# Index preparation of graph 1 by chain over 99 partitions in a GNN and mixture-of-experts kernel

**Profiler page.** One profiled execution on the slowest core, in us unless ns is written; L12 is line 12 of the kernel. 1 busy time (PEld: TensorE's weight loads), 2 busy tenths in 40 slices (PEclk: granted clock), 3 DMA queues, 4 the chain that ended last, 5 costly groups with the idle time before them and its releaser, 6 DMA issues. The chain is left out here.

```text
span 2740.5 us, 25470 instructions
## 1 busy us (share of the span) xinstructions
PE 1771.3 (65%) x7322; PEld 1382.7 (50%) x7322; DVE 1931.3 (70%) x3693; ACT 653.7 (24%) x1403; POOL 1755.4 (64%) x1787
## 2 busy tenths in 40 slices
PE   3631530547555454666663596999999999995226
PEld 2420210435444343334343575888888888884215
DVE  7787896999978788777675545666566656666628
ACT  6710000313332222223232431111111211110013
POOL 0000677777777777777734777777777777777560
PEclk9865775768777676878885588999999999997557
DMA  5120304657666566577657531122222222125426
GB/s 164 41 29 17 95 8 128 229 174 237 237 236 211 194 211 200 174 238 237 211 185 237 153 85 27 47 59 53 46 52 47 54 47 64 35 66 180 143 71 254
DMA packets 154185, 354.77 MB, mean 129 GB/s; under 512 B 55510, under 2 KB 96518, under 8 KB 144406
## 3 DMA queue, kind: packets, MB, share of 16 engines
q1 hardware_dynamic: 68303, 196.54, 20.1%
q0 software_dynamic: 69936, 121.07, 18.4%
q10 hardware_dynamic: 15866, 36.29, 3.4%
HBM read 181.01 MB, written 172.19 MB: 129 GB/s over the span
## 5 line engine op out<-in xcount | busy, mean ns | idle before, releaser
L622 POOL DMA_INDIRECT at_ring<-table,e_col x768 | 735.8, 958 | 234.1 <-issue 232.9
L2100 POOL DMA_INDIRECT at_ring<-table,at_idx x693 | 681.0, 983 | 211.1 <-issue 210.5
L2192 PE MATMUL at_psS<-at_ring,at_hot 128*128 128x260 f32 x1584 | 439.0, 441 | 93.1 <-DVEq L2298 85.8
L2192 PEld LDWEIGHTS at_psS<-at_ring,at_hot 128*128 128x128 f32 x1584 | 321.6, 219 | 202.1 <-issue 80.6
L1524 PE MATMUL ffn_psH<-xnT,ffn_space 128*128 (+1 forms) x896 | 362.5, 548 | 0.3 <-ACT ffn_space L1586 0.3
L1537 PE MATMUL ffn_psY<-ffn_space 128*128 128x256 f32 x1568 | 358.3, 381 | 0.0
L905 DVE SCALAR_TENSOR_TENSOR pick_prod<-const_iota,pick_tile,pick_rows 128x400 f32<-128x400 f16 x246 | 144.0, 627 | 301.0 <-PE pick_rows L877 286.5
L2214 ACT ACTIVATE at_ring<-at_psS 128x520 f32<-128x520 f32 (+1 forms) x432 | 237.7, 567 | 453.1 <-PE at_psS L2192 453.1
L1537 PEld LDWEIGHTS ffn_psY<-ffn_space 128*128 128x128 f32 x1568 | 299.8, 191 | 58.9 <-issue 17.8
L1524 PEld LDWEIGHTS ffn_psH<-xnT,ffn_space 128*128 128x128 f32 x896 | 268.5, 312 | 47.5 <-issue 2.4
L1586 ACT ACTIVATE ffn_space<-ffn_psH,ffn_b 128x448 f32<-128x448 f32 x224 | 129.7, 630 | 666.6 <-PE ffn_psH L1524 666.6
(11 more groups left out here) (407 smaller groups left out, 2509.4 us busy)
## 6 DMA issues: line engine op xcount, KB each, us to landing
at_sums<-at_ring SPq DMA_DIRECT2D x72, 1452.0 KB, 6.0
products<-ffn_space ACTq DMA_DIRECT2D x28, 512.0 KB, 2.6
at_ring<-table,e_col POOLq DMA_INDIRECT x867, 2.4
at_sums<-at_ring SPq DMA_DIRECT2D x16, 768.0 KB, 3.3
late_space<-products SPq DMA_DIRECT2D x24, 512.0 KB, 7.1
at_ring<-table,at_idx POOLq DMA_INDIRECT x693, 2.8
products<-ffn_space ACTq DMA_DIRECT2D x28, 384.0 KB
late_space<-products SPq DMA_DIRECT2D x24, 384.0 KB, 8.4
```

Of the source, the lines that this page charges most:

```text
L622: g.indirect_dma_start(self.ring[z][:, k, 0:TW], None, self.table, bass.IndirectOffsetOnAxis(ap=self.runs.col[:, u * U + k:u * U + k + 1], ...
L2100: g.indirect_dma_start(self.ring[z][:, k, 0:self.TW], None, self.table, bass.IndirectOffsetOnAxis(ap=self.idx[:, z, k:k + 1], axis=0)).the ...
L2192: last = pe.matmul(self.psS[at % 2][:, k - lo, 0:TW], self.hot[:, b, k, :], rows[:, b * self.SUB + k, 0:TW], start=True, stop=True)
```

**Timings so far.**

| what | value |
|---|---|
| time, median of 3 (lowest, highest) | 2744.31 us (2742.25, 2746.22) |
| profiled execution: its time, its span | 2742.6 us, 2740.5 us |
| busy share of the span: PE, DVE, POOL, ACT | 65%, 70%, 64%, 24% |
| preparation begins, first gather of the stage | 270.5 us, 287.65 us |
| 24 transposes of the columns (PE) ahead of it | 280.15 us, 5.32 us busy |
| preparation after the ranks (DVE), begin to `s_index` | 375.2 us to 410.5 us |
| 49 start writes (POOL) | 333.5 us to 406.1 us |
| `seeds` read from DRAM, issued to landed | 410.6 us to 423.8 us |
| 12 scans of `fill_runs` (DVE) | 424.1 us to 450.2 us |
| `units` stored, issued to landed | 450.3 us to 464.7 us |
| first gather into the third slot | 465.43 us |
| granted TensorE clock, 275 to 466 us, and after 1460 us | 0.68, 0.87 |

**Computes.**

```python
x = x + gnn(layernorm(x), stack([src, dst]), W, a_l, a_r)     # block 1: graph attention, 4 heads of 64
x = x + ffn(layernorm(x), ..., edge_index)                    # block 2: gates from a second graph, 4 experts

def gnn(x, edge, W, a_l, a_r):
    h = (x @ W).reshape(N, H, F)
    h_l, h_r = (a_l * h).sum(-1), (a_r * h).sum(-1)
    row, col = edge
    e = leaky_relu(h_l[row] + h_r[col], 0.2)
    m = segment_max(e, row)
    ex = exp(e - m[row])
    att = ex / maximum(segment_sum(ex, row)[row], 1e-16)
    return segment_sum(att[:, :, None] * h[col], row).reshape(N, H * F)
```

**Patch.** The preparation (but for the ranks) goes over 99 partitions with one chain of 1016 edges each, not over 33 partitions with three chains each. `newrun` and `endrun` are made by chain and copied to the layout by group by six SyncE transfers. The copy of the codes by chain (`by_chain`) is no longer loaded or decoded apart. The first rows are read by one indirect gather, not three. `seeds` is one buffer in `hot`, not three of which two lie in the ring slot, and SyncE releases the third slot after the scans of `fill_runs`, ahead of the stores of `units`.

```diff
-        self.colf = slot[0:WIDE, 0:at].rearrange("p (g m) -> p g m", g=GROUPS)
...
-        homes = [slot[0:WIDE, 0:M * HEADS], slot[0:WIDE, M * HEADS:2 * M * HEADS], spare[0:WIDE, 0:M * HEADS]]
-        self.seeds = [home.rearrange("p (m h) -> p m h", h=HEADS) for home in homes]
+        self.code, self.colf, self.place, self.rowf, self.run_end = [slot[0:CHAINS, i * M:(i + 1) * M] for i in range(5)]
...
+        self.seeds = spare[0:CHAINS, 0:M * HEADS].rearrange("p (m h) -> p m h", h=HEADS)

     def load(self, sp):
-        sp.dma_start(self.code, self.flat[0:x.slots].bitcast(I32).rearrange("(g i m) -> i g m", g=GROUPS, i=WIDE))\
-            .then_inc(self.s_code, 16)
+        for lo, hi in self.SPLIT:                      # (0, 96), (96, CHAINS)
+            sp.dma_start(self.code[lo:hi, :], chains[lo:hi, :]).then_inc(self.s_code, 16)
...
-        for lo, hi in (0, 96), (96, CHAINS):
-            sp.dma_start(self.by_chain[lo:hi, :], chains[lo:hi, :]).then_inc(self.s_chain, 16)

     def fill(self, sp):
+        sp.wait_ge(self.s_new, 1)
+        for by_group, by_chain in (x.newrun, self.newrun), (x.endrun, self.endrun):
+            for g in range(GROUPS):
+                sp.dma_start(by_group[:, g, :], by_chain[g * WIDE:(g + 1) * WIDE, :]).then_inc(self.s_runs, 16)
         sp.wait_ge(self.s_index, 1)
         sp.wait_ge(self.s_set, 16 * x.T)
-        for g in range(GROUPS):
-            sp.dma_start(self.seeds[g], self.by_group(g)).then_inc(self.s_seed, 16)
+        for lo, hi in self.SPLIT:
+            sp.dma_start(self.seeds[lo:hi, :, :], starts[lo:hi, :, :]).then_inc(self.s_seed, 16)
         sp.wait_ge(self.s_filled, 1)
+        sp.wait_ge(self.s_runs, 16 * 2 * GROUPS)
+        for stored in self.att.s_stored[2]:
+            sp.sem_inc(stored, 16)
...                                                    # three stores of units, as before
         sp.wait_ge(self.s_units, 16 * GROUPS)
-        for stored in self.att.s_stored[2]:
-            sp.sem_inc(stored, 16)

     def set_starts(self, g):
-        for n in range(GROUPS):
-            g.indirect_dma_start(self.row0[:, n, :], ...)
+        g.indirect_dma_start(self.row0[:, :], ...)

     def vector(self, v):                               # all on [99, 1016], was [33, 3, 1016]
-        for g in range(GROUPS):
-            q.step(v.tensor_tensor_scan(backwards(rowf[:, g, :]), backwards(x.endrun[:, g, :]), backwards(self.place),
-                                        -BIG, ALU.add, ALU.max))
+        do(v.tensor_tensor_scan(backwards(self.run_end), backwards(self.endrun), backwards(self.place), -BIG, ALU.add, ALU.max))
...
-        v.wait_ge(self.s_chain, 32)
-        chain, chain_i = self.by_chain, self.by_chain.bitcast(I32)
-        do(v.tensor_scalar(chain_i, chain_i, COL_BITS, (1 << ROW_BITS) - 1, ALU.logical_shift_right, ALU.bitwise_and))
-        do(v.tensor_copy(chain, chain_i))

     def fill_runs(self, v):
-        for g in range(GROUPS):
-            for h in range(HEADS):
-                q.step(v.tensor_tensor_scan(self.seeds[g][:, :, h], x.newrun[:, g, :], self.seeds[g][:, :, h], -BIG,
-                                            ALU.add, ALU.max))
+        for h in range(HEADS):
+            q.step(v.tensor_tensor_scan(self.seeds[:, :, h], self.newrun, self.seeds[:, :, h], -BIG, ALU.add, ALU.max))

     def turn_index(self, pe, which, rows):             # 8 transposes of 99 rows, were 24 of 33
```

More of the change, by code:

```diff
@@ L1800, in __init__ @@
         self.newrun, self.endrun = sb("newrun", [WIDE, GROUPS, M], BF16), sb("endrun", [WIDE, GROUPS, M], BF16)
-        self.start_idx, self.row0_idx = sb("start_idx", [P, T], I32), sb("row0_idx", [WIDE, GROUPS], I32)
+        self.start_idx, self.row0_idx = sb("start_idx", [P, T], I32), sb("row0_idx", [CHAINS, 1], I32)
         self.end_idx, self.fix_idx, self.first_row, self.last_row = kept
 class ChainRuns:
+    SPLIT = (0, 96), (96, CHAINS)
     def __init__(self, nc, sems, q, ctx, tag, index, edges, flat, tiles, att, own, own_table, starts, c):
@@ L1819, in __init__ @@
         slot, spare = att.ring[2][:, :, :].rearrange("p u w -> p (u w)"), att.hot[:, :, :, :].rearrange("p b u l -> p (b u l)")
-        at = GROUPS * M
-        self.colf = slot[0:WIDE, 0:at].rearrange("p (g m) -> p g m", g=GROUPS)
[L1822 to L1827, removed]
+        self.code, self.colf, self.place, self.rowf, self.run_end = [slot[0:CHAINS, i * M:(i + 1) * M] for i in range(5)]
+        self.new, at = self.colf, 5 * M
+        self.end = slot[0:CHAINS, at:at + K * P].rearrange("p (k l) -> p k l", l=P)
+        at += K * P
+        self.newrun, self.endrun = [slot[0:CHAINS, at + i * M // 2:at + (i + 1) * M // 2].bitcast(BF16) for i in range(2)]
+        self.tmp = slot[0:CHAINS, at + M:at + M + K]
         self.even, self.prior, self.itmp, self.itmp2 = [spare[:, i * self.J:(i + 1) * self.J].bitcast(I32) for i in range(4)]
-        self.rowf = spare[0:WIDE, 0:GROUPS * M].rearrange("p (g m) -> p g m", g=GROUPS)
-        homes = [slot[0:WIDE, 0:M * HEADS], slot[0:WIDE, M * HEADS:2 * M * HEADS], spare[0:WIDE, 0:M * HEADS]]
-        self.seeds = [home.rearrange("p (m h) -> p m h", h=HEADS) for home in homes]
-        self.row0 = ctx.enter_context(nc.sbuf_tensor(f"{tag}_row0", [WIDE, GROUPS, HEADS], F32))
+        self.seeds = spare[0:CHAINS, 0:M * HEADS].rearrange("p (m h) -> p m h", h=HEADS)
+        self.row0 = ctx.enter_context(nc.sbuf_tensor(f"{tag}_row0", [CHAINS, HEADS], F32))
         self.div = [ctx.enter_context(nc.sbuf_tensor(f"{tag}_div{i}", [P, x.T], F32)) for i in range(4)]
@@ L1837, in __init__ @@
         assert x.T % BATCH == 0
-        self.s_code, self.s_even, self.s_chain, self.s_place = sem("code_in"), sem("even_in"), sem("by_chain_in"), sem("place")
+        self.s_code, self.s_even, self.s_place = sem("code_in"), sem("even_in"), sem("place")
         self.s_colf, self.s_turn, self.s_col, self.s_starts = sem("colf"), sem("index_turned"), sem("col"), sem("starts_found")
@@ L1841, in __init__ @@
         self.s_seed, self.s_filled, self.s_units = sem("seed"), sem("filled"), sem("units")
+        self.s_new, self.s_runs = sem("new_made"), sem("runs_by_group")
     def load(self, sp):
         x = self.index
-        sp.dma_start(self.code, self.flat[0:x.slots].bitcast(I32).rearrange("(g i m) -> i g m", g=GROUPS, i=WIDE))\
-            .then_inc(self.s_code, 16)
+        chains = self.flat[0:x.slots].rearrange("(p m) -> p m", p=CHAINS)
+        for lo, hi in self.SPLIT:
+            sp.dma_start(self.code[lo:hi, :], chains[lo:hi, :]).then_inc(self.s_code, 16)
         codes = self.flat[0:P * self.J].bitcast(I32).rearrange("(p j) -> p j", p=P)
@@ L1850, in load @@
             sp.dma_start(self.prior[lo + 1:hi + 1, :], codes[lo:hi, :]).then_inc(self.s_even, 16)
-        chains = self.flat[0:x.slots].rearrange("(p m) -> p m", p=CHAINS)
-        for lo, hi in (0, 96), (96, CHAINS):
-            sp.dma_start(self.by_chain[lo:hi, :], chains[lo:hi, :]).then_inc(self.s_chain, 16)
-    def by_group(self, g):
-        return self.starts[g * WIDE * self.index.M:(g + 1) * WIDE * self.index.M, :].rearrange("(i m) h -> i m h", i=WIDE)
     def fill(self, sp):
         x = self.index
+        sp.wait_ge(self.s_new, 1)
+        for by_group, by_chain in (x.newrun, self.newrun), (x.endrun, self.endrun):
+            for g in range(GROUPS):
+                sp.dma_start(by_group[:, g, :], by_chain[g * WIDE:(g + 1) * WIDE, :]).then_inc(self.s_runs, 16)
         sp.wait_ge(self.s_index, 1)
         sp.wait_ge(self.s_set, 16 * x.T)
-        for g in range(GROUPS):
-            sp.dma_start(self.seeds[g], self.by_group(g)).then_inc(self.s_seed, 16)
+        starts = self.starts[0:x.slots, :].rearrange("(p m) h -> p m h", p=CHAINS)
+        for lo, hi in self.SPLIT:
+            sp.dma_start(self.seeds[lo:hi, :, :], starts[lo:hi, :, :]).then_inc(self.s_seed, 16)
         sp.wait_ge(self.s_filled, 1)
+        sp.wait_ge(self.s_runs, 16 * 2 * GROUPS)
+        for stored in self.att.s_stored[2]:
+            sp.sem_inc(stored, 16)
         for g in range(GROUPS):
             sp.dma_start(self.units[:, g, :, :].rearrange("k i n -> i k n"),
-                         self.seeds[g].rearrange("p (k l) h -> p k (l h)", k=x.steps)).then_inc(self.s_units, 16)
+                         self.seeds[g * WIDE:(g + 1) * WIDE, :, :].rearrange("p (k l) h -> p k (l h)", k=x.steps))\
+                .then_inc(self.s_units, 16)
         sp.wait_ge(self.s_units, 16 * GROUPS)
-        for stored in self.att.s_stored[2]:
-            sp.sem_inc(stored, 16)
     def places(self, g):
@@ L1878, in set_starts @@
         x = self.index
-        for n in range(GROUPS):
-            g.indirect_dma_start(self.row0[:, n, :], None, self.own_table,
-                                 bass.IndirectOffsetOnAxis(ap=x.row0_idx[:, n:n + 1], axis=0),
-                                 bounds_check=x.T * P - 1, oob_is_err=False).then_inc(self.s_row0, 16)
```

(66 more changed lines are left out.)

**Effect.** Change in run time: -1.1%.

| | median of the kernel before, us | median of this one, us | ratio, 95% interval |
|---|---|---|---|
| the change | 2743.93 | 2714.49 (2712.54 to 2716.91) | 0.9893, 0.9875 to 0.991 |
| the change, once more beside later runs | 2741.93 | 2712.13 (2711.07 to 2714.32) | 0.9893, 0.9878 to 0.9908 |

The account below looks back on a forecast made before the run. POOL was taken to bound the stage, its gains reaching the end. Five terms of 6.6, 2.5, about 6, 7.3 and 7.0 us summed to 29 us less, giving 2716 us, 8 in 10 between 2707 and 2729 us.

Parts of the forecast that it names:

- five terms: Gains on POOL up to the third slot: 6.6, 2.5, about 6, 7.3 and 7.0 us, together 29 us.
- That POOL bounds the stage: From 466 us to the stage's end POOL's gathers wait only for issue; its gain by 465 us should reach the end.
- The wait for the columns ahead of the first gather: POOL's 16.02 us wait before its first gather was to shrink by 6.6 us.
- The terms of DVE and PE: Before the first gather: two DVE operations at about 0.7 us each save 3.7 us, 8 transposes at 2.0 us save 3.3.
- The term of the load: Before the first gather: a second load was to cost 0.4 us.
- Two gathers of first rows less: On POOL, two fewer first-row gathers at 1.25 us each were to save 2.5 us.
- The start writes beside DVE's preparation: On POOL, 378.6 to 399.5 us: 9.6 us too much; DVE's work shrinking from 23 to 8 us returns about 6 us.
- The gathers beside the seed scans: On POOL, four gathers instead of twelve were to take 1.86 us, not 0.95 us, saving 7.3 us.
- The wait for the third slot: POOL's 7.0 us wait was to go: POOL arrives at about 436 us, scans end near 417 us.
- The way to a slower kernel: Later stages get a clock some 4% lower, giving 2755 us; chance of slower by over 0.2% was 0.03.

**Why the prediction was right.**

The forecast was 2716 us with a range of 2707 to 2729 us; the measured median is 2714.49 us. The sum of the five terms was 29 us, and 29.4 us were measured. So close a sum is in part luck: measured up to the third slot, two terms came out 1.3 and 1.4 us larger than forecast and three 0.1, 0.3 and 1.1 us smaller.

The main cause: in this stage POOL issues 792 indirect gathers and, after the first 33 of them, 49 start writes, one behind the other. Its queue bounds the stage, and up to the third slot it now loses 30.5 us less. Two of its waits shrink by 14.6 us together (7.9 us ahead of the first gather, 6.7 us for the third slot), it gives up 2.4 us of gathers, and 13.6 us come from issues that DVE's long instructions no longer slow down.

- That POOL bounds the stage, and that what it gains early reaches the end, was right. Ten more gathers on POOL, whose data nobody uses, moved the last gather of the stage by 13.7 us relative to the first and made the kernel 11 to 13 us slower. Eight more scans on DVE with one input in PSUM, which slow no gather, delayed DVE's first unit by 19.8 us and left the kernel at 2713.18 us.
- The wait for the columns ahead of the first gather was forecast to fall by 6.6 us and fell by 7.9 us. The terms of DVE and PE held (0.69 and 0.69 us for two operations, 2.03 us for 8 transposes). The term of the load had the wrong sign: the second transfer was charged with a loss of 0.4 us, but DVE began 0.9 us sooner by the clock of the profile, of which 0.1 us is an earlier start of the stage. Why the load landed sooner stays open. This front (columns cut and turned by chain), put into the old kernel alone, gave 7.0 us at the end (ratio 0.9976).
- Two gathers of first rows less: forecast 2.5 us, measured 2.4 us.
- The start writes beside DVE's preparation: forecast 6 us, measured 7.4 us. The forecast scaled the loss with DVE's working time there, from 23 to 8 us; that time was right (23.6 and 8.9 us), the scaling was not. The loss goes with the kind and the length of the single DVE instruction: 16 copies of 0.72 us with 11.5 us of work in all cost POOL 0.19 us for each gather, 1.6 us together, where operations of 1.7 to 3.3 us had cost 9.7 us in 20 us of work. A single-input operation of 3.32 us just ahead of those, in the kernel before, cost nothing: two start writes beside it took 0.98 us each.
- The gathers beside the seed scans: forecast 7.3 us, measured 6.2 us. Slow gathers fell from 12 to 4 as forecast, which is 7.3 us; 0.8 us come back as two other gathers that were slowed by 0.35 and 0.5 us (1.30 and 1.46 us), and the first beside a scan takes 2.10 us. That the scans are the cause was an inference from one coincidence in time and is now shown: eight more scans with both inputs in SBUF slowed eight more gathers, and the kernel took 2721.39 us; eight with one input in PSUM slowed none, and it took 2713.18 us.
- The wait for the third slot: forecast 7.0 us, measured 6.7 us (the rest is the usual issue gap). The prediction said that POOL asks at 436 us and the scans end near 417 us; it was 434.9 and 410.6 us. (Its own parts, 391, 13 and 9, add up to 413 and not to 417 us, with no effect on the sum. DVE's first unit came 42.4 us sooner, not 33.) It compared POOL with the end of the scans alone, as if the early release were needed, and the release is worth nothing here: with the slot released only after the stores of `units`, at about 421 us, the kernel took 2716.38 us, ratio 0.9897 against 0.9893. Shorter scans and an earlier seed load had made room already.
- The way to a slower kernel, a lower granted clock in the later stages, did not occur: the granted clock behind the stage is 0.87 as before, over the whole span 0.807 (0.802). Behind the stage 3.5 us of the profiled gain are lost again, which is within the scatter of single executions (2712.5 to 2716.9 us). Of these, 2.2 us are POOL's indirect DMAs at two lines behind the stage, L557 and L1004, which were busy for 158.3 us and before for 156.1 us.
- DVE's 36.3 us less work is not the reason; that it is near the gain is chance. The second half of the change put into the old kernel (seed buffer, first rows and scans by chain, early release) gave 14.7 us, the front 7.0 us; the remaining 7 to 8 us agree with the 7.4 us of the start writes, which the rest of the preparation brings. That rest was not tried alone.

What stays open: whether the early release helps where the seeds and the long scans stay as they were. In the kernel before it can't stand alone, because two of the three seed buffers lie in the slot itself.

**What to carry to other kernels.**

Find the queue that never waits in the long loop and price a change by what that queue gains, also ahead of the loop; here 36 us of DVE work mattered only where POOL waited for it or was slowed by it. Where POOL issues many indirect DMAs, look at the DVE instructions with two inputs in SBUF, and at the f32 copies and casts, that run beside them: spread over more partitions they get short, and one input in PSUM took the scans of this kernel off POOL's path altogether. An early release is worth something only if the consumer asks between the two events, so compare those three times first.

**What the runs showed of the hardware.**

- A scan of 1016 elements takes 2.2 us over 33 partitions (26.2 us for 12) and over 99 (8.77 us for 4), a two-input comparison 1.21 us over 99x1015 and 3.32 us over 33x3045: here the free size set the time, not the number of partitions.
- A POOL indirect DMA every 1.25 us (0.95 us and a gap of 0.30) becomes one every 2.16 us beside scans that come every 2.17 us, every 2.31 us beside scans of 2.30 us, every 1.45 us beside copies of 0.72 us and every 1.33 us beside two-input operations of 0.66 us. These are whole numbers of DVE instructions, and it was not expected. It reads as if an issue is let in only between two such DVE instructions; the runs show the periods, not the mechanism.
- Not every long DVE instruction does this. Beside a single-input operation of 3.32 us (int32, 33x3048) start writes stayed at 0.98 us, and beside a two-input operation of 6.69 us with one input in PSUM, at 287.80 us of the kernel before, the gathers stayed at 0.95 us.
- The page "SBUF — State Buffer" of the Trainium skill, section "SBUF: two separate sides", calls the ports that VectorE and GpSimd share an exclusive lock that is held for a whole instruction, so that the loser blocks and does not share bandwidth. The whole-number periods agree with it.
- Scans with one of two inputs in PSUM take the same 2.30 us each (18.43 us for eight) as with both in SBUF, and leave POOL at 0.95 us.
